# A mixture-of-experts router before its first pass: who normalises the rows, in which order the two sides go, and what paces the scatters

### What does this kernel compute?

```python
x = x + 0.5 * moe(layernorm(x))          # x: 16 x 256 tokens of 128 channels
x = x + attention(layernorm(x))
x = x + 0.5 * moe(layernorm(x))

def moe(xt):                             # 16 experts, each token goes to 2 of them
    logits = xt @ Wg.T + bg
    top_vals, top_idx = top_k(logits, 2)
    rw = softmax(top_vals)
    gu = xt @ Wgu[e] + bgu[e]            # for the token's experts e
    gate, up = min(gu[::2], 7), clip(gu[1::2], -7, 7)
    out_e = ((up + 1) * gate * sigmoid(1.702 * gate)) @ Wd[e] + bd[e]
    return sum(rw * out_e)
```

### What was edited?

Rows of groups 1 to 7 are normalised by ScalarE as `rstd * x + shift`, with `shift` made by VectorE. VectorE takes side 0 through to its table before the statistics of groups 4 to 7 (`spread_of(3)`) and the adjusting of the expert weights. TensorE's ranks of a group stand behind the next group's logits within a side. On GpSimd the first 21 scatters stand ahead of the last root, 16 more follow it, and these 37 wait only for their positions; the other 27 are paced by the first pass's pairs. The split of the projection's bias and the adjusting of the attention weights go into the first pass.

```diff
 # SyncE
-            sp.wait_ge(s_setup, 3)
-            for r, part in enumerate((bias_hi, bias_mid, bias_lo)):
-                sp.dma_start(bias3[r:r + 1, :], part[:, :]).then_inc(s_bias3, 16)
...
                 experts(first)
+                if f == 0:
+                    sp.wait_ge(s_setup, 3)
+                    for r, part in enumerate((bias_hi, bias_mid, bias_lo)):
+                        sp.dma_start(bias3[r:r + 1, :], part[:, :]).then_inc(s_bias3, 16)
 # GpSimd
                     for group, (lo, hi) in enumerate(GROUPS[:-1]):
                         root(0, group, lo, hi)
-                    scatter(0, range(0, 3))
+                    scatter(0, range(0, 21))
                     root(0, len(GROUPS) - 1, *GROUPS[-1])
-                    by_router = [pace for q in range(1, NQ) for pace in [(s_logit, q + 1)] * 2 + [(s_rank, q + 1)] * 3]
+                    scatter(0, range(21, 37))
                     by_pairs = [pace for k in range(1, PAIRS) for pace in [(s_xTp, k)] + [(s_y, k - 3)] * (k in (5, 9, 13, 17))]
-                    scatter(0, range(3, 64), by_router + by_pairs[0:61 - len(by_router)])
+                    scatter(0, range(37, 64), by_pairs)
 # ScalarE
+                def normalise(q):
+                    act.wait_ge(s_shift, root_of(q) + 1)
+                    for t in range(QUAD * q, QUAD * q + QUAD):
+                        last = nc.scalar.activation(rows_of(0, q)[:, t - QUAD * q, 0:LAST], xr[:, t, 0:LAST], ACT.Identity, bias=shift[:, t:t + 1], scale=rstd[:, t:t + 1])
+                    last.then_inc(s_xn, 1)
                 if f == 0:
-                    for q in range(NQ):
+                    evac_xn(0, 0)
+                    normalise(1)
+                    for q in range(1, NQ):
+                        if q + 1 < NQ and q != QSIDE - 1:
+                            normalise(q + 1)
                         evac_xn(0, q)
+                        if q == QSIDE - 1:
+                            normalise(q + 1)
 # VectorE
+                if p == 0 and t == 1:
+                    prepare(k)
...
+                def prepare(k):
+                    if k == 0:
+                        split_biases()
+                    if k == 2:
+                        adjust_attention()
...
+                    def shift_of(group):
+                        lo, hi = GROUPS[group]
+                        ts = slice(QUAD * lo, QUAD * hi)
+                        dve.wait_ge(s_rstd, group + 1)
+                        nc.vector.scalar_tensor_tensor(out=shift[:, ts], in0=mv[:, ts, 0], scalar=-1.0, in1=rstd[:, ts],
+                                                       op0=ALU.mult, op1=ALU.mult).then_inc(s_shift, 1)
                     normalise(0)
+                    shift_of(0)
                     spread_of(1)
                     spread_of(2)
+                    shift_of(1)
+                    shift_of(2)
                     for q in range(NQ):
-                        if 0 < q < NQ - 1:
-                            normalise(q + 1)
                         read_logits(q)
                         top2(q)
-                        if q == 0:
-                            normalise(1)
-                        if q == 1:
-                            split_biases()
-                        if q == 2:
-                            adjust_attention()
-                        if 3 <= q < 7:
-                            adjust(q - 3)
                         read_ranks(q)
                         positions(q)
-                        if q == 0:
-                            spread_of(3)
                         if q == QSIDE - 1:
                             table(0)
+                            spread_of(3)
+                            adjust(0)
+                            shift_of(3)
+                            for n in range(1, 4):
+                                adjust(n)
                     table(1)
 # TensorE
-                    for q in range(NQ + 1):
-                        if q < NQ:
+                    for side in range(SIDES):
+                        for q in range(side * QSIDE, (side + 1) * QSIDE):
                             transposes(q)
                             logits(q)
-                        if q != 1:
-                            ranks(max(q - 1, 0))
-                        if q == QSIDE:
-                            table(0)
-                    table(1)
+                            if q % QSIDE > 0:
+                                ranks(q - 1)
+                        ranks((side + 1) * QSIDE - 1)
+                        table(side)
```

More of the change, by code:

```diff
@@ L359, in build_block @@
         s_moved = sem("s_moved")
+        s_shift = sem("s_shift")
         a_Tp = sem("a_Tp")
@@ L864, in _, with attention_vector @@
                     weigh_tokens()
-        def attention_vector(dve, ch, router, in_tiles):
+        def attention_vector(dve, ch, router, prepare, in_tiles):
             def row(x, i):
@@ L1219, in adjust_attention @@
                     nc.vector.tensor_tensor(w_in[0:LAST, :], w_in[0:LAST, :], w_in_last[0:LAST, :], ALU.subtract).then_inc(s_asetup, 1)
+                def prepare(k):
[3 more added lines that the diff above has]
+                        adjust_attention()
                 if f == 0:
-                    first_pair, units = attention_vector(dve, ch, router, in_tiles)
+                    first_pair, units = attention_vector(dve, ch, router, prepare, in_tiles)
                     def spread_of(group):
```

### What does the profiler show before the change?

One profiled execution on the slowest core, in us unless ns is written; L12 is line 12 of the kernel. 1 busy time (PEld: TensorE's weight loads), 2 busy tenths in 40 slices (PEclk: granted clock), 3 DMA queues, 4 the chain that ended last, 5 costly groups with the idle time before them and its releaser, 6 DMA issues.

```text
span 706.6 us, 19082 instructions
## 1 busy us (share of the span) xinstructions
PE 495.6 (70%) x6427; PEld 345.6 (49%) x6427; DVE 487.0 (69%) x2463; ACT 329.3 (47%) x650; POOL 342.3 (48%) x355
## 2 busy tenths in 40 slices
PE   2444588987669888878798788796767689886000
PEld 2333466775535455545455454454445568665000
DVE  7778577886857687878777887666526489767612
ACT  1002376874424666645556465343425368755000
POOL 3767455353455364635454555334533400366774
PEclk9999999998858999999999999777858789999555
DMA  9931354553737070707052342501102335553422
GB/s 274 353 104 55 90 164 149 152 160 94 238 110 245 26 253 19 255 18 245 25 180 92 130 140 100 182 28 44 49 24 89 95 100 145 141 147 113 134 82 63
DMA packets 107380, 90.22 MB, mean 128 GB/s; under 512 B 11041, under 2 KB 99618, under 8 KB 106914
## 3 DMA queue, kind: packets, MB, share of 16 engines
q1 hardware_dynamic: 72706, 59.78, 27.2%
q0 software_dynamic: 8192, 16.79, 8.1%
q10 hardware_dynamic: 26400, 12.61, 6.1%
HBM read 47.19 MB, written 41.94 MB: 126 GB/s over the span
## 4 chain that ended last, share of the span: by engine, by line
PE 44%; DVE 20%; issue 15%; ACT 6%; POOL 6%; another core or an unknown queue 4%; ACTq 2%; DMA 2%; SPq 1%; DVEq 0%; POOLq 0%
PE banks L1728 9%; PE banks L1498 5%; POOL by_token L528 5%; DVE by_token L908 5%; PE banks L1383 3%; PE banks L1739 3%; PE banks L1348 2%; PE banks L1716 2%; PE banks L1636 2%; PE banks L1439 2%; PE banks L1415 2%; ACTq L860 2%; PE banks L1424 2%; PE banks L1521 2%
## 5 line engine op out<-in xcount | busy, mean ns | idle before, releaser
L908 DVE CUSTOM_DVE_ANT_0 by_token<-banks,konst_sb 128x256 f32<-128x256 f32 (+1 forms) x512 | 151.5, 353 | 50.7 <-PE banks L1383 41.9
L593 POOL DMA_INDIRECT rows_by_expert<-by_token,posi x120 | 118.0, 983 | 112.9 <-DVE maxima L925 45.2
L1728 PE MATMUL banks<-xT,pT 128*64 128x128 f32 x1536 | 115.5, 293 | 26.0 <-ACT xT L850 11.8
L713 ACT ACTIVATE pT<-banks 128x1536 f32<-128x1536 f32 x64 | 92.7, 1449 | 83.5 <-PE banks L1439 82.1
L1728 PEld LDWEIGHTS banks<-xT,pT 128*64 128x64 f32 x1536 | 89.3, 145 | 47.6 <-issue 29.6
L528 POOL DMA_INDIRECT yg<-results_by_tile,tilepos x64 | 62.0, 968 | 80.9 <-DVE maxima L925 43.6
L844 ACT ACTIVATE pT<-w_experts 128x384 f32 x192 | 89.8, 516 | 17.1 <-issue 5.4
L528 POOL DMA_INDIRECT by_token<-results_by_tile,tilepos x64 | 62.1, 970 | 70.6 <-DMA results_by_tile<-ysb 42.4
L1272 DVE SCALAR_TENSOR_TENSOR sig<-banks,sig 128x256 f32<-128x256 f32 x96 | 40.3, 420 | 47.5 <-ACT sig L854 36.4
L1739 PE MATMUL banks<-pT,gT 128*64 128x128 f32 x768 | 64.0, 285 | 3.1 <-DVE gT L1275 1.3
L1498 PE MATMUL banks<-pT,by_token 128*32 128x256 f32 (+1 forms) x1024 | 62.4, 367 | 0.0
(11 more groups left out here) (165 smaller groups left out, 1028.7 us busy)
## 6 DMA issues: line engine op xcount, KB each, us to landing
xt<-rows_by_expert SPq DMA_DIRECT2D x192, 64.0 KB
results_by_tile<-ysb ACTq DMA_DIRECT2D x96, 128.0 KB
q_stack<-q_by_part SPq DMA_DIRECT2D x8, 1024.0 KB
k_stack<-k_by_part SPq DMA_DIRECT2D x8, 1024.0 KB
q_by_part<-q_parts SPq DMA_DIRECT2D x16, 384.0 KB
k_by_part<-k_parts SPq DMA_DIRECT2D x16, 384.0 KB
x_resident<-in_x SPq DMA_DIRECT2D x8, 256.0 KB, 5.9
w_experts<-in_w_gu SPq DMA_DIRECT2D x1, 2048.0 KB
```

The costliest lines, as they stand in the source:

```text
L593: pool.indirect_dma_start(out=rows_dram, out_offset=bass.IndirectOffsetOnAxis(ap=posi[:, c:c + 1], axis=0), in_=rows_of(f, q)[:, j // TOPK ...
L713: nc.scalar.activation(pT[:, s % 2, :], banks[:, 3:6, :].rearrange("p a q -> p (a q)"), ACT.Exp, scale=SCALE).then_inc(a_exp, 1)
L908: nc.vector.tensor_tensor_reduce(masked[:, (3 * g + qt) * P:(3 * g + 2 * qt + 1) * P], of, lag, 1.0, NEG * NEG_BELOW, ALU.add, ALU.max, by ...
L1728: last = nc.tensor.matmul(bank[2 + k % 2][h * HALF:(h + 1) * HALF, at:at + P], w_tile[:, 2 * k + i, which * F + h * HALF:which * F + (h + ...
```

### How fast was the old version?

| | |
|---|---|
| median of 3 runs | 707.38 us (699.57 to 709.18) |
| the profiled execution | 708.5 us, span 706.6 us |
| mean granted TensorE clock | 0.88 |
| busy over the span | PE 70%, DVE 69%, POOL 48%, ACT 47% |
| stretch 0 to 39.4 us | DVE busy 30.0, POOL 22.0, PE 14.8, ACT 4.3 us; DMA 315 GB/s |
| stretch 39.4 to 60 us | DVE busy 16.5, POOL 13.4, PE 8.4, ACT 1.2 us; DMA 39 GB/s |
| stretch 60 to 72 us | DVE busy 8.4, POOL 9.3, PE 3.8, ACT 3.2 us; DMA 66 GB/s |

### What did the forecast say?

The prediction took the first pass's start to be bound by a VectorE chain ending in the second table. Pass start 1.5 us later and half a microsecond at the boundary made about +2 on 707.4: 709 us, between 701 and 716.

### Faster or slower?

Slower: a run takes 3.0% more time than it did.

| | before | changed |
|---|---|---|
| median of 10 runs | 704.88 us (699.57 to 709.18) | 727.44 us (721.19 to 728.90) |
| ratio | | 1.030, 95% interval 1.026 to 1.034 |
| profiled execution, its span | 708.5, 706.6 us | 726.67, 724.8 us |
| mean granted TensorE clock | 0.88 | 0.892 |
| first pair of the first pass turned on TensorE | 77.93 us | 94.21 us |

The changed kernel is 3% slower. The pass starts 16.3 us later, is 16.5 us behind at its 24th pair, and loses another 2.1 us at the boundary between the passes; from there to the 48th pair little is added (56.65 against 56.25 us). The spans of the two profiled executions differ by 18.2 us, the medians by 22.56. The granted clock was 1.00 in every stretch ahead of the first pass, before and after, so it has no part in the late start.

The account below looks back on a forecast made before the run.

Parts of the forecast that it names:

- The pass starts when the second side's table is done: Ahead of the first expert pass: its start is released by the second table on VectorE, not by first-side rows in DRAM.
- The first logits wait for the third root, the first scatter comes near 20 us, 21 scatters end near 46.5: Router start: VectorE shifts groups two and three before reading logits; first scatter near 20 instead of 16.65 us.
- The statistics of the last four groups are there by about 41 us, so the root behind the scatters ends near 49.5: Last root on GpSimd, behind 21 scatters: takes 2.96 us, ends near 49.5; VectorE idles some 8 us.
- Four groups take 4.7 us each from the fifth group's logits on: Second side's router: 6.2 us a group before, less 1.1 and 1.2, plus about 0.8; four end near 74.
- The second table takes up to 7.7 us because loads are issued beside it: Second table on VectorE: between 2.9 and 7.7 us, so the pass starts near 79.4, 1.5 us later.
- The last scatter one pair later costs half a microsecond at the boundary of the passes: Between the passes: last scatter moves one pair back from 123.28 us, may hold second-pass loads by half a microsecond.
- The rival that the prediction named for a slower kernel, scatters running at 1.77 us each: Unpaced scatters on GpSimd at 1.77 us: root and pass 11 us later, 722 us; slower by over 2%, chance 0.04.

### Why was the prediction wrong?

The forecast was 709 us, no change within 2%; the kernel took 727.44. **The main cause is the two unbroken runs of scatters that the change makes on GpSimd (21 from 19.4 to 45.9 us, 16 from 57.6 to 79.5): while they last, other engines go on late from semaphore waits that the profile shows to be met.** By subtraction they account for all of the 16.3 us by which the first expert pass started late. In the changed kernel VectorE stood 10.2 us, from 71.7 to 81.9 us, for ranks that TensorE had finished at 72.4, and waits of 0.2 to 3.4 us from the fourth group's choice of experts to the last statistics delayed the fourth variance, that of the last four groups, to 53.3 us. With three pauses of about 2 us put into the second run, the 10.2 us were gone and the first expert pass began at 84.1 instead of 94.2 us; the kernel was then 10.9 us slower than the one before it instead of 22.6. In the kernel before, most scatters of the router also wait for its logits and ranks; with nothing but this pacing taken away it showed a wait of 8.2 us and became 10.4 us slower (ratio 1.0135, 1.0078 to 1.0191).

Step by step:

- *The pass starts when the second side's table is done.* Right: it began at 94.21 us, released by that table.
- *The first logits wait for the third root, the first scatter comes near 20 us, 21 scatters end near 46.5.* Right: 13.5, 19.4 and 45.9 us.
- *The statistics of the last four groups are there by about 41 us, so the root behind the scatters ends near 49.5.* This step failed first. It took VectorE's steps at the durations that they have when nothing holds them. The sum had no term for waits of this kind. The statistics were ready at 53.3 us, and the root ended at 57.4. Where GpSimd had gaps of up to 2.9 us between the scatters of that stretch, with all else the same on VectorE, they were ready at 39.1.
- *Four groups take 4.7 us each from the fifth group's logits on.* It failed in the same way. From the logits' copy at 63.2 us to the last positions at 91.5 us it took 28.2 us, and 10.2 of these are the one wait; the other 18 are the forecast's 18.8.
- *The second table takes up to 7.7 us because loads are issued beside it.* The reason was wrong. In the kernel before, VectorE stood between the steps of that table while the first pass's loads were issued, and so the loads were blamed. But scatters ran there too, and the last of VectorE's long waits in that table ended at 76.8 us, 2.2 us after the last scatter of the run, while the loads went on to 78.8. With the run of scatters ended at 72.9 us and the same eight loads issued from 75.0 to 79.3, VectorE was held nowhere; and in the changed kernel the second table, with neither scatters nor these loads beside it, took 2.8 us. The sign of what was to come stood in the trace of the kernel before and was read as something else.
- *The last scatter one pair later costs half a microsecond at the boundary of the passes.* Right in kind, too small: the step from the 24th to the 25th pair took 3.54 instead of 1.43 us. It took 3.4 to 4.0 us in all six kernels with the new order, and 1.43 in the old order without its pacing; in all eight kernels the 25th pair's rows were copied 5.9 to 6.5 us after the last scatter began. So these 2 us are a cost of the change apart from the held waits.

The rival that the prediction named for a slower kernel, scatters running at 1.77 us each, did not come: they kept 1.26 us. That its 722 us lie near the measured time is chance.

An unbroken run did not always hold the others at once. In the kernel before, 18 scatters went out from 51.1 to 74.6 us, and VectorE's waits stayed at 0.48 us or less until 68.5; only then came waits of up to 1.4 us, most of them in the second table:

```profile
51.14 1.25 POOL L593 DMA_INDIRECT rows_by_expert<-by_token,posi  x1 [3.55 <-PE banks L1651]
...
68.53 0.23 DVE L1093 TENSOR_TENSOR rank<-banks,konst_sb 128x64 f32<-128x64 f32 x1 [0.48 <-PE banks L1651]
...
73.64 0.96 POOL L593 DMA_INDIRECT rows_by_expert<-by_token,posi  x1 [0.31 <-issue]
...
76.83 0.17 DVE L1184 TENSOR_TENSOR hot<-below 128x16 f32<-128x16 f32 x1 [1.09 <-DVE below L1182]
```

Three of the first five of these scatters were stretched to between 1.08 and 1.55 us; whether that kept the waits short isn't shown.

Two other explanations fall. It is not a large number of scatters under way: with at most three in flight and the same spacing the wait was 10.3 us. It is not a lock between VectorE and GpSimd alone either: ScalarE stood too, from the end of the transposes at 73.3 us to 81.9. The Trainium skill, "SBUF — State Buffer", section "SBUF: two separate sides", has VectorE and GpSimd share one pair of ports, the loser blocked for a whole instruction, and ScalarE and TensorE never waiting on anyone. By that rule VectorE could be held for one scatter at a time, 0.96 us here, and ScalarE not at all, so it does not explain these waits.

What the pacing did in the kernel before was not read as a cost or a gain in the prediction: it tied GpSimd to the router. When the router was held up, the scatters ran out of permission, GpSimd stopped at 47.6 us, and 1.6 us later the router went on. With the pacing put back into the changed kernel and nothing else, the longest wait of the second run fell from 10.2 to 3.3 us, the pass started at 87.3 instead of 94.2 us, and the kernel took 718.72 us beside 703.63 for the one before.

What stays open: by which path an unbroken run of scatters delays the others' waits, what decides when the hold sets in (no trace here shows either), and what the new order costs without such runs, beyond the 2 us at the boundary. By subtraction, the 7.6 us that GpSimd stood for the variance and the 9.7 us that the long wait has over a usual one (0.48 us) come to more than the 16.3 us by which the pass started late. But with the runs cut short in both stretches (one wait of 5.5 us was left) the pass did start at 80.4 us, and then waited for its loads, since the first side's scatters ended 8.6 us later than in the kernel before; that kernel took 720.93 us beside 709.84. No run had both the waits gone and the loads on time.

### What carries over to other kernels?

A wait that paces a side engine may be what keeps the other engines of the core answering: before taking it out, look in the trace for engines that go on only after that engine has paused. A releaser that the profile can't name, at an instruction whose inputs are ready, is such a sign. Durations of steps that were measured beside a paced stream don't hold beside an unbroken one, so a sum over them needs a term for it, or a run.

### What did the runs show of the hardware?

- While indirect scatters are issued every 1.26 us without a gap (0.96 us each, then 0.30), engines can stay at a semaphore wait that is met by the records: after 8 scatters in the first run of the changed kernel, after 11 in the second (the first two of them took 1.9 to 2.1 us). In eight places of seven kernels such a wait ended 1.6 to 3.5 us after GpSimd paused, the kernel before among them (47.59 to 49.20 us); others, of up to 3.9 us, ended while scatters still went out. With gaps of 1.5 to 2 us after every fourth scatter the waits for the ranks were 0.47 to 1.01 us.
- The issuing of plain loads slows too: SyncE took 9.74 and 10.18 us for eight loads of 64 KB beside scatters, and 4.33 us for the same eight with GpSimd idle.
- Scatters and the root on GpSimd took longer beside VectorE's subtractions with two SBUF inputs: two scatters 2.06 and 1.89 us instead of 0.96 beside three of them, and the root 3.84 instead of 2.96 us. The Trainium skill, "SBUF — State Buffer", section "SBUF: two separate sides", tells of an exclusive lock on the shared ports for such a pair, and these numbers fit it on GpSimd's side. On VectorE's side no hold shows: a subtraction that began 0.13 us after a scatter (62.41 after 62.28 us in the kernel before) took its usual 1.21 us.
